# Two or four adjacent rows to a partition, strided transposes, and another order of the first loads

## The diff under test

Before, partition p holds rows p and 128 + p of a weight (two pieces of 1 KB), and tokens p, 128 + p, 256 + p, 384 + p of a chunk. After it, the partition holds rows 2p and 2p + 1, adjacent in memory, and tokens 4p to 4p + 3. The transposes put rows and tokens back in order by a stride: in their output for the weights, the mask and `x`, in their input at the end. The first loads change their order (the low-rank rows later, the mask ahead of the last weight), ScalarE issues its two loads ahead of its first activation, and it scales the third and fourth weight ahead of the low-rank rows.

```diff
-    x_t = x.rearrange("b (t p) d -> p b t d", p=P)
-    out_t = out.rearrange("b (t p) d -> p b t d", p=P)
+    x_t = x.rearrange("b (c p t) d -> p b c t d", p=P, t=TC)
+    out_t = out.rearrange("b (c p t) d -> p b c t d", p=P, t=TC)
...
-                sp.dma_start(l1_nat[:, g, :, :], l1_w[g, :, :].rearrange("(k p) d -> p k d", p=P)
+                sp.dma_start(l1_nat[:, g, :, :], l1_w[g, :, :].rearrange("(p k) d -> p k d", k=KD)
...
-            for g in range(G):
-                if g == 2:
+            for g in range(G - 1):
+                load_l1(g)
+                if g == 3:
                     sp.dma_start(as_nat[:, :], lora_a.rearrange("e r c -> (e r) c")).then_inc(s_as, 16)
-                load_l1(g)
-            sp.dma_start(mask_nat[:, :, :], l1_mask.rearrange("(k p) d -> p k d", p=P)).then_inc(s_mask, 16)
+            sp.dma_start(mask_nat[:, :, :], l1_mask.rearrange("(p k) d -> p k d", k=KD)).then_inc(s_mask, 16)
+            load_l1(G - 1)
...
-            act.wait_ge(ident_ok, 1)
-            nc.scalar.activation(pad[:, 0:4], ident[:, 0:4], ACT.Copy).then_inc(warm, 1)
             for k in range(KD):
                 act.dma_start(bs_nat[:, k, :, :], lora_b[:, k * P:(k + 1) * P, :].rearrange("e p r -> p e r")
                               ).then_inc(s_bs, 16)
+            act.wait_ge(ident_ok, 1)
+            nc.scalar.activation(pad[:, 0:4], ident[:, 0:4], ACT.Copy).then_inc(warm, 1)
...
             for g in range(2):
                 scale_l1(g)
+            act.wait_ge(bst_tp, 1)
+            nc.scalar.activation(bs_t[:, :], banks[5][:, 0:D], ACT.Copy).then_inc(bst_ok, 1)
+            for g in range(2, 4):
+                scale_l1(g)
             act.wait_ge(loras_ok, 1)
             act.wait_ge(s_as, 16)
             for b in range(B):
                 nc.scalar.activation(as_w[:, b, :], as_nat[:, :], ACT.Copy, scale=lora_s[:, b:b + 1]
                                      ).then_inc(asw_ok, 1)
-            act.wait_ge(bst_tp, 1)
-            nc.scalar.activation(bs_t[:, :], banks[5][:, 0:D], ACT.Copy).then_inc(bst_ok, 1)
-            for g in range(2, 4):
-                scale_l1(g)
...
-                        mm = nc.tensor.transpose(acc[2 * k + c][:, t * P:(t + 1) * P],
+                        mm = nc.tensor.transpose(acc[2 * k + c][:, :].rearrange("f (p t) -> f t p", t=TC)[:, t, :],
...
+            def every_second(bank, k, o):
+
+                return bank[:, k * D:(k + 1) * D].rearrange("i (p o) -> i o p", o=KD)[:, o, :]
...
-                        mm = nc.tensor.transpose(w1t_bank(b)[:, k * D + o * P:k * D + (o + 1) * P],
+                        mm = nc.tensor.transpose(every_second(w1t_bank(b), k, o),
...
-                            t0 = T + (c * TC + 2 * n + i) * P
                             mm = nc.tensor.transpose(out_bank(c, n)[:, i * D + m * P:i * D + (m + 1) * P],
-                                                     x_f[:, m, t0:t0 + P], ident[:, :])
+                                                     x_block(1, m, c).rearrange("f (p t) -> f t p", t=TC)[:, 2 * n + i, :],
+                                                     ident[:, :])
```

More of the change, by code:

```diff
@@ L280, in load_l1 @@
             def load_l1(g):
-                sp.dma_start(l1_nat[:, g, :, :], l1_w[g, :, :].rearrange("(k p) d -> p k d", p=P)
+                sp.dma_start(l1_nat[:, g, :, :], l1_w[g, :, :].rearrange("(p k) d -> p k d", k=KD)
                              ).then_inc(s_l1[g], 16)
             def load_x(b, c):
-                sp.dma_start(x_nat[:, b, c * TC:(c + 1) * TC, :], x_t[:, b, c * TC:(c + 1) * TC, :]
+                sp.dma_start(x_nat[:, b, c * TC:(c + 1) * TC, :], x_t[:, b, c, :, :]
                              ).then_inc(s_x[b][c], 16)
@@ L382, in _ @@
                 t0 = c * TC + 2
-                sp.dma_start(out_t[:, 1, t0:t0 + 2, :], x_nat[:, 0, t0:t0 + 2, :]).then_inc(stored, 16)
+                sp.dma_start(out_t[:, 1, c, 2:4, :], x_nat[:, 0, t0:t0 + 2, :]).then_inc(stored, 16)
             sp.wait_ge(stored, 16 * (CH * KD * NQ + CH * 2))
@@ L682, in _ @@
                 act.wait_ge(out_ok[0], c + 1)
-                act.dma_start(out_t[:, 1, c * TC:c * TC + 2, :], x_nat[:, 0, c * TC:c * TC + 2, :]
+                act.dma_start(out_t[:, 1, c, 0:2, :], x_nat[:, 0, c * TC:c * TC + 2, :]
                               ).then_inc(stored, 16)
@@ L781, in _ @@
                 for o in range(KD):
-                    mm = nc.tensor.transpose(banks[6][:, k * D + o * P:k * D + (o + 1) * P],
+                    mm = nc.tensor.transpose(every_second(banks[6], k, o),
                                              mask_nat[:, o, k * P:(k + 1) * P], ident[:, :])
```

## What the kernel has to compute

```python
# x: (2, 1024, 256); cond: (2, 8); weight: (8, 256, 256); mask: (256, 256)
x = x + x @ W_base.T + b_base + 2 * einsum('bter,eor,be->bto', einsum('btc,erc->bter', x, As), Bs, cond)
w_bot = einsum('bg,got->bot', cond, weight * mask)      # eight weights summed per batch
x = x + einsum('bnt,bot->bno', x, w_bot) + bias
x = x + moe(x, cond)        # softmax, 2 experts of 8 per batch, and a shared one
x = x + expert_mlp(x, cond) # the one expert with the largest cond
```

## Where the time went without the edit

| What | Value |
|---|---|
| median of three runs | 467.53 us |
| profiled execution: time, span | 468.56 us, 466.5 us |
| TensorE busy | 455.7 us (98% of the span) |
| VectorE, ScalarE, GpSimd busy | 78%, 70%, 66% |
| mean granted clock of TensorE | 0.998 |
| DMA rate from 8 to 12 us | 385 GB/s |
| start of the last store's issue | 463.4 us |

### Its profile

The page is one execution under the profiler, slowest core; times in us unless marked ns, Lnnn a source line. Parts: engine busy times, 40 slices in busy tenths (PEclk is TensorE's granted clock), DMA queues, the critical chain, the costliest instruction groups (busy, mean ns, idle before and its releaser), DMA issues.

```text
span 466.5 us, 6369 instructions
## 1 busy us (share of the span) xinstructions
PE 455.7 (98%) x2036; PEld 374.6 (80%) x2036; DVE 365.8 (78%) x464; ACT 328.5 (70%) x621; POOL 309.0 (66%) x306
## 2 busy tenths in 40 slices
PE   7989999999999999999999999999999999998995
PEld 6878888888888888888888888888888888776874
DVE  5798577888887677667868887876768787999876
ACT  6667766787777766677667877787667767887652
POOL 4978466766786666756776776766776666769710
PEclk9999999999999999999999999999999999999999
DMA  8910040364401654013040040310400000000043
GB/s 260 383 57 1 0 137 0 98 116 58 136 1 58 144 70 136 0 23 115 1 130 6 1 135 1 90 47 1 135 1 0 1 2 0 1 1 0 1 74 107
DMA packets 58977, 29.52 MB, mean 63 GB/s; under 512 B 40385, under 2 KB 53313, under 8 KB 58945
## 3 DMA queue, kind: packets, MB, share of 16 engines
q1 hardware_dynamic: 56320, 28.47, 22.0%
q10 hardware_dynamic: 2624, 0.66, 0.6%
HBM read 27.02 MB, written 2.10 MB: 62 GB/s over the span
## 4 chain that ended last, share of the span: by engine, by line
PE 90%; DVE 6%; issue 2%; DMA 1%; SPq 0%; ACT 0%; DVEq 0%
PE bank L866 21%; PE bank L807 18%; PE bank L809 18%; PE bank L813 18%; PE bank L869 10%; PE bank L763 2%; DVE g_f L1128 1%; DMA l_nat<-in_L_cond_weight_dram 1%; DVE bank L968 1%; DVE t_lo L1086 1%; DVE h_lo L1135 1%; DVE top_p L998 0%; PE bank L879 0%; PE bank L718 0%; PE bank L737 0%
## 5 line engine op out<-in xcount | busy, mean ns | idle before, releaser
L807 PE MATMUL bank<-t_hi,gu_hi 128*128 128x512 f32 x392 | 153.1, 391 | 1.3 <-DVE m_lo L1038 1.3
L813 PE MATMUL bank<-t_lo,gu_hi 128*128 128x512 f32 x392 | 152.8, 390 | 0.2 <-POOL t_lo L455 0.2
L809 PE MATMUL bank<-t_hi,gu_lo 128*128 128x512 f32 x392 | 152.6, 389 | 0.0
L1135 DVE TENSOR_TENSOR h_lo<-g_f,h_hi 128x512 fp32r<-128x512 f32 x112 | 113.9, 1017 | 36.0 <-ACT h_hi L603 35.9
L603 ACT ACTIVATE h_hi<-g_f 128x512 fp32r<-128x512 f32 x112 | 70.4, 630 | 46.1 <-DVE g_f L1123 35.2
L866 PE MATMUL bank<-h_hi,dn_lo 128*128 128x512 f32 x224 | 87.9, 392 | 2.4 <-DVE h_lo L1135 2.4
L445 POOL TENSOR_TENSOR gu_lo<-s_f,gu_hi 128x512 fp32r<-128x512 f32 x56 | 73.8, 1318 | 23.4 <-ACT gu_hi L558 23.4
L807 PEld LDWEIGHTS bank<-t_hi,gu_hi 128*128 128x128 f32 x392 | 73.6, 188 | 17.4 <-DVE m_lo L1038 1.7
L866 PE MATMUL bank<-h_hi,dn_hi 128*128 128x512 f32 x224 | 87.3, 390 | 0.0
L813 PEld LDWEIGHTS bank<-t_lo,gu_hi 128*128 128x128 f32 x392 | 73.6, 188 | 16.2 <-POOL t_lo L455 0.6
L809 PEld LDWEIGHTS bank<-t_hi,gu_lo 128*128 128x128 f32 x392 | 73.6, 188 | 15.0
(11 more groups left out here) (119 smaller groups left out, 602.2 us busy)
## 6 DMA issues: line engine op xcount, KB each, us to landing
raw_gu<-n_L_cond_skill_gate_dram SPq DMA_DIRECT2D x8, 512.0 KB, 4.0
raw_gu<-in_L_cond_skill_up_dram SPq DMA_DIRECT2D x8, 512.0 KB, 5.5
raw_dn<-n_L_cond_skill_down_dram SPq DMA_DIRECT2D x8, 512.0 KB, 6.3
l_nat<-in_L_cond_weight_dram SPq DMA_DIRECT2D x8, 256.0 KB, 4.6
x_nat<-in_x_dram SPq DMA_DIRECT2D x4, 512.0 KB, 6.2
raw_dn<-_L_cond_shared_down_dram SPq DMA_DIRECT2D x4, 512.0 KB, 7.2
raw_gu<-_L_cond_shared_gate_dram SPq DMA_DIRECT2D x3, 512.0 KB, 4.4
raw_gu<-in_L_cond_shared_up_dram SPq DMA_DIRECT2D x3, 512.0 KB, 5.4
```

The source lines that it names most:

```text
L807: nc.tensor.matmul(bank[:, :], gu_hi[:, n % 2, a, w, :], t_hi[b][:, t, :], start=start, stop=False, skip_group_check=True)
L809: nc.tensor.matmul(bank[:, :], gu_lo[:, n % 2, a, w, :], t_hi[b][:, t, :], start=False, stop=False, skip_group_check=True)
L813: nc.tensor.matmul(bank[:, :], gu_hi[:, n % 2, a, w, :], t_lo[b][:, t, :], start=False, stop=True, skip_group_check=True).then_inc(made, 1)
L1135: nc.vector.tensor_tensor(h_lo[:, t, :], g_f[:, t, :], h_hi[:, t, :].bitcast(F32), ALU.subtract).then_inc(hlo_ok, 1)
```

## Expected

The prediction took TensorE to bound the kernel over its whole length, with the change acting in head and tail. The head, about 0 us, and the tail's saving, perhaps 0.2 us, led to 467.3 us, range 466.2 to 468.5 us.

## Measured

Change in run time: +0.3%.

In paired runs, 16 of each, the changed kernel takes 469.30 us (median; 468.78 to 471.08) against 468.06 us for the kernel before (467.49 to 469.27). The ratio is 1.003, with a 95% interval of 1.0019 to 1.0041: slower by about 0.3%, some 1.2 to 1.4 us. The profiled execution of the changed kernel took 469.06 us, with a span of 467.0 us.

The account below looks back on a forecast made before the run.

Parts of the forecast that it names:

- the later start: Head: scaled low-rank rows follow two more weight scalings, so the sum's transposes begin not before about 12.7 us, 0.3 later.
- the products: Head, TensorE: the low-rank products, 7.90 to 10.78 us before, were to start at about 9.1 us and take 2.88 us.
- the 0.66 us put down for the mask: Head, TensorE: time allowed for the mask between the low-rank products and the first transpose of the summed weights, 0.66 us.
- The few tenths from larger pieces: Head: larger pieces should bring the first loads a few tenths sooner, cancelling the 0.3 us of later transposes.
- VectorE's gain: Head, sum over eight weights: at most 0.67 us of idleness won back, but its last step only some 0.2 us earlier.
- The strides: Strided transposes were taken as unchanged in time.
- The feared doubling: End: 16 output transposes, 2.17 us, take twice as long; with the head's 0.3 us, 470.0 us; slower side's chance 0.11.
- The 0.2 us at the tail: Tail: stores in larger pieces were to save perhaps 0.2 us.

## Looking back

### Why the prediction was wrong

It forecast 467.3 us, within 466.2 to 468.5 us: 0.2 us less than the 467.53 us that three runs of the kernel before had given. Measured were 469.30 us against 468.06 us, 1.24 us more.

- **The main cause.** Scaling the third and fourth weight ahead of the low-rank rows, and loading those rows later, leaves TensorE idle for 2.58 us in the head, and behind that its granted clock falls to 0.50 for about 3.4 us. The first transpose of the summed weights starts at 14.37 us instead of 12.34 us. The new orders by themselves, with the old layout, cost as much as the whole change (469.39 us, ratio 1.0029), and the layout by itself costs nothing (467.58 us, ratio 0.9987). With the load and the scaling of the low-rank rows put back, and a second effect (below) taken out, nothing is left of the loss: 467.56 us against 467.52 us.
- **The step that failed.** The prediction saw the later start: it put the products at 9.1 us, "2.88 us for them", and so the first transpose of the sum at about 12.7 us, 0.3 us late. It priced the products at the clock of the profile before, without asking what the idle time ahead of them does to the clock; they took 4.5 us. With the gap filled by idle matmuls the clock stayed at 1.00, the products took 2.86 us and the first transpose came at 12.71 us; in the changed kernel it came at 14.37 us. The missing term is 1.66 us of half clock. That 12.71 us agrees with the summed 12.7 us is luck in part: the products started at 9.58 us, 0.5 us later than summed, since the first weights were there later, and from their end to the first transpose it took 0.27 us, not the 0.66 us put down for the mask.
- The Trainium skill, in TensorE: Matmul & The Clock Gate, Part 1, "What's actually happening", says that the throttled clock is the default state and that activity releases it. The trace agrees: 1.00 ahead of the idle stretch, 0.50 (1.2 GHz) from about 10.2 us, some 0.6 us behind its end, and 1.00 again from about 13.6 us, with TensorE at work all the while.
- **The few tenths from larger pieces did not come.** They were to cancel the 0.3 us. The second weight's first use is at 6.19 us instead of 5.82 us, the first one's on VectorE at 5.12 us instead of 4.84 us. With the layout alone the second weight's first use is at 5.99 us, with the orders alone at 6.18 us, so in these single profiles most of the delay goes with the orders. Only later did the loads run faster, 410 GB/s against 385 GB/s from 8 to 12 us, and that comes from the layout (407 GB/s by itself; the orders by themselves 384 GB/s).
- **VectorE's gain was read rightly and was worthless.** Its sum of the weights is ready at 12.10 us instead of 12.29 us, the 0.2 us that was forecast, since the eighth weight now lands last. TensorE is not there to use it.
- **The strides were taken as free, and nearly are.** The 32 transposes of `x` into a strided output take 272 ns as before. Only at the end, where the strided side is read, does the weight load take 211 ns instead of 140 ns; all 16 transposes take 2.26 us instead of 2.17 us. The feared doubling did not come.
- **The 0.2 us at the tail came.** From the start of the output transposes to the end of the span it is 5.81 us (467.0 - 461.19) instead of 6.02 us (466.5 - 460.48). The gain lies behind the last copy, 2.8 us in every profile with the new layout and 3.1 us in those with the old one. It is small beside the loss in the head.
- **Why 2 us became 1.2 us.** The kernel before loses about 1 us of its own in about half of its executions. Tiny softmax operations of the router, on the chain that TensorE waits for at 30 to 33 us, wait for GpSimd's 128x512 subtractions: two products take 2.23 us and a sum 1.19 us in its profile, 1.12 us and 0.16 us in the changed kernel's, and 0.36 us and 0.16 us where GpSimd does not run. The changed kernel arrives later and, in its profile, meets a hole between two subtractions. With these operations moved to the start in both kernels, the kernel before takes 467.52 us, without its upper group, and the changed one 469.45 us: 1.93 us apart. That the faster executions of the kernel before are those in which the products meet one subtraction is not shown directly, as none of them was profiled; it rests on this move and on the kernel with the layout alone, where the products took 1.12 us and the time was 467.58 us. The prediction left this stretch out, and took the median of three runs, two of them in the lower group, for the kernel's time.
- The same meeting explains why removing the cause seemed to give back only half: with the low-rank rows put back early the kernel took 468.68 us, and its products met two subtractions (2.23 us); with the router's operations moved as well it took 467.56 us, as the kernel before with that move (467.52 us). With the gap filled it took 468.79 us, and the products 2.24 us.
- The Trainium skill, in SBUF — State Buffer, "SBUF: two separate sides", describes a pair of SBUF ports that VectorE and GpSimd share as an exclusive lock: of a GpSimd operation and a VectorE operation that runs in a two-port mode or has two SBUF inputs, whichever starts first holds it for its whole instruction. The times in the trace agree: the products begin at 29.91 us and end at 32.14 us, the GpSimd operations they overlap end at 30.88 and 32.11 us. No view shows the mode in which the products ran, and that the ports are the reason, and not something else common to both engines, was not tried by itself.
- **The clock or the late start.** With the router's operations moved, the changed kernel took 468.86 to 470.69 us in eleven executions at a mean granted clock of 0.991 to 0.996, and 467.43 us in one at 1.000, no more than the kernel before with the move. As far as one execution without a profile can tell, the whole loss is the clock, and the later start alone costs nothing. The changed kernel with the gap filled and the router's operations moved, which would decide it, was not run.

### What to carry to other kernels

When a change lets TensorE wait, look at the granted clock behind the wait, and price the matmuls there at both levels; a few idle matmuls in front of the wait tell in one run how much of the delay is the clock. When a kernel's times fall into two groups, find which one the profile shows before counting a saving or a loss from it: a small change of timing elsewhere can decide the group. Small VectorE operations on a critical chain belong where GpSimd is quiet.

### What the runs showed that was not expected

- The clock fell in the kernel before with the router moved too: there TensorE was idle for 1.55 us ahead of the low-rank columns' transposes, and the granted clock was 0.50 from 8 to 11 us. But its products had started at 8.15 us, the first transpose of the sum came at 12.86 us, and the time stayed at 467.78 us in that execution. Here the fallen clock cost TensorE only what reached beyond its next wait: VectorE's sum was ready at 12.44 us, 0.42 us ahead of the transpose.
- The changed kernel's times have two groups of their own, 468.78 to 469.39 us at a mean granted clock of 0.996 and 470.0 to 471.1 us at 0.993. Over 467 us these means amount to some 3.7 and 6.5 us at half clock (an estimate from the two means alone). Of the changed kernel only the faster group was profiled (0.50 for about 3.4 us). The kernel with the orders alone was profiled at 470.18 us and 0.993, and there the clock was 0.50 from about 8.4 to 15.2 us. So the clock probably stays down longer behind the same wait in some executions.
- Moving four small operations and two exponentials to the start, meant only as a test, made the kernel before faster by 0.17% (ratio 0.9983, 0.997 to 0.9996): its slower group is gone.
